# Graph network kernel: comparison weights in PSUM, and the first dense pass in three sets of blocks

### Which function is being tuned?

```python
edge_index = jnp.stack([src, dst])
h = jnp.maximum(_layernorm(x, axis=-1), 0.0)
x = x + _L0_gnn_ref(h, edge_index, ...)   # weights from an MLP of both ends of an edge
h = jnp.maximum(_layernorm(x, axis=-1), 0.0)
x = x + _L1_gnn_ref(h, edge_index, ...)   # two normalised segment sums
h = jnp.maximum(_layernorm(x, axis=-1), 0.0)
x = x + _L2_gnn_ref(h, src, dst, ...)     # one plain segment sum
h = jnp.maximum(_layernorm(x, axis=-1), 0.0)
x = x + _L3_gnn_ref(h, edge_index, ...)   # three normalised segment sums
```

### Which lines change?

The comparison's second tensor, bf16 in SBUF, is copied once as f32 into two PSUM banks that are free during the comparisons, and read from there. The first dense pass has three sets of blocks, each with its spare block, in place of two: the first ends at block 28 instead of 34.

```diff
-SETS = ((0, 34), (34, 49))
+SETS = ((0, 28), (28, 40), (40, 49))
 EARLIER = len(SETS) - 1
 SPARE = DB
 BLOCKS = DB + len(SETS)
...
-EARLY = [[], []]
+EARLY = [[], [], []]
...
+        ps_weight = ps[:, 2 * BANK:4 * BANK].rearrange("p (t e) -> p t e", t=RUN_TILES)
...
             nc.vector.tensor_copy(key_rows[:, :, :].rearrange("p c j -> p (c j)"), ps_keys).then_inc(key_rows_set, 1)
 
+            link(nc.vector.tensor_copy(ps_weight, first_weight[:, :, :]))
+
...
                 nc.vector.scalar_tensor_tensor(same[r % 2][:, 0:r + 1, :], key_row[:, n % KEYS, 0:r + 1, :], key[:, t:t + 1],
-                                               first_weight[:, RUN_TILES - 1 - r:RUN_TILES, :], ALU.is_equal, ALU.mult,
+                                               ps_weight[:, RUN_TILES - 1 - r:RUN_TILES, :], ALU.is_equal, ALU.mult,
                                                accum_out=count[:, batch % 2, r * S + i:r * S + i + 1]).then_inc(compared, 1)
```

### Where does the old version spend its time?

The page is one execution under the profiler, slowest core; times in us unless marked ns, Lnnn a source line. Parts: engine busy times, 40 slices in busy tenths (PEclk is TensorE's granted clock), DMA queues, the critical chain, the costliest instruction groups (busy, mean ns, idle before and its releaser), DMA issues.

```text
span 4825.7 us, 77607 instructions
## 1 busy us (share of the span) xinstructions
PE 3796.4 (79%) x24618; PEld 2622.9 (54%) x24618; DVE 2739.5 (57%) x11192; ACT 1132.0 (23%) x3386; POOL 1822.9 (38%) x1749
## 2 busy tenths in 40 slices
PE   3454445444456676629999999999999999999999
PEld 2333333333356566516666666666666666666665
DVE  6999989999989999822233434344433333332111
ACT  1222222222278888600000111111100000000000
POOL 4777777777777777777720000000000000000000
PEclk8555555555567767759999999999999999999999
DMA  5777777777655555215555555555555655555665
GB/s 134 251 235 232 225 241 232 226 241 232 188 132 138 138 138 139 53 52 183 176 179 168 175 179 175 161 167 167 168 166 189 193 187 180 192 190 181 198 200 163
DMA packets 393122, 864.14 MB, mean 179 GB/s; under 512 B 73964, under 2 KB 254652, under 8 KB 386204
## 3 DMA queue, kind: packets, MB, share of 16 engines
q1 hardware_dynamic: 318876, 769.66, 50.6%
q0 software_dynamic: 69312, 87.75, 7.2%
q10 hardware_dynamic: 4544, 1.77, 0.2%
HBM read 709.55 MB, written 149.43 MB: 178 GB/s over the span
## 4 chain that ended last, share of the span: by engine, by line
PE 56%; POOL 26%; issue 10%; DMA 5%; DVE 2%; SPq 0%; POOLq 0%; ACT 0%; DVEq 0%
PE ps L998 49%; POOL rows L640 17%; POOL adj L648 9%; DMA adj<-count,place 3%; PE ps L1032 2%; DMA rows<-table,src_of 1%; PE ps L1041 1%; PE ps L1008 1%; PE ps L984 1%; PE ps L1044 1%; PE ps L1021 1%; DMA h_rows<-rows 0%; DVE same L1260 0%; DMA spare_sum<-key_list 0%; SPq L512 0%
## 5 line engine op out<-in xcount | busy, mean ns | idle before, releaser
L998 PE MATMUL ps<-parts,halves 128*128 128x384 bf16 x14504 | 2465.8, 326 | 90.1 <-DMA halves<-adj 90.1
L998 PEld LDWEIGHTS ps<-parts,halves 128*128 128x128 f16 x14504 | 1420.2, 98 | 968.1 <-DMA halves<-adj 90.3
L640 POOL DMA_INDIRECT rows<-table,src_of x880 | 970.6, 1103 | 315.7 <-issue 261.3
L1457 DVE TENSOR_REDUCE summed_f<-ps 128x128 f32<-128x384 f32 x252 | 140.6, 558 | 1483.7 <-PE ps L1008 1392.2
L648 POOL DMA_INDIRECT adj<-count,place x832 | 827.0, 994 | 286.0 <-issue 239.5
L1260 DVE SCALAR_TENSOR_TENSOR same<-spare_sum,key,first_weight 128x128 bf16<-128x128 f32 (+3 forms) x832 | 673.8, 811 | 52.8 <-DMA spare_sum<-key_list 52.7
L923 PE MATMUL ps<-weight_parts,onehot_b 128*128 128x4 bf16 x880 | 130.8, 184 | 463.1 <-DVE weight_parts L1321 458.8
L909 PE MATMUL ps<-dst_mlp,onehot_t 128*128 x2640 | 367.3, 232 | 139.1 <-DVE pre L1294 111.5
L794 ACT COPY source_t<-ps 128x128 f32<-128x128 f32 x196 | 52.2, 266 | 1587.6 <-PE ps L1021 1587.6
L909 PEld LDWEIGHTS ps<-dst_mlp,onehot_t 128*128 128x128 bf16 x2640 | 274.5, 104 | 221.8 <-issue 161.3
L923 PEld LDWEIGHTS ps<-weight_parts,onehot_b 128*128 128x128 bf16 x880 | 91.4, 104 | 542.0 <-issue 520.6
(11 more groups left out here) (248 smaller groups left out, 3534.6 us busy)
## 6 DMA issues: line engine op xcount, KB each, us to landing
halves<-adj SPq DMA_DIRECT2D x296, 800.0 KB, 4.4
halves<-adj SPq DMA_DIRECT2D x296, 768.0 KB, 4.5
adj<-slot_of SPq DMA_DIRECT2D x51, 1568.0 KB
h_rows<-rows SPq DMA_DIRECT2D x220, 256.0 KB, 3.0
rows<-h_rows SPq DMA_DIRECT2D x220, 256.0 KB
spare_sum<-key_list SPq DMA_DIRECT2D x104, 512.0 KB, 5.7
low_row<-low_list SPq DMA_DIRECT2D x220, 128.0 KB
rows<-table,src_of POOLq DMA_INDIRECT x880
```

Source lines behind the costliest of these rows:

```text
L640: nc.gpsimd.indirect_dma_start(out=rows_0[:, g % RING, s, :], out_offset=None, in_=table[:, :], in_offset=bass.IndirectOffsetOnAxis(ap=src ...
L998: last = nc.tensor.matmul(ps_sum[u % 3], halves[:, n % AR, c - at, :], parts[q % 2][:, c, :, :].rearrange("p t d -> p (t d)"), start=(c == ...
```

### How long did it take before?

| what | value |
|---|---|
| time, median of 3 | 4823.45 us (4820.6 to 4828.68) |
| profiled execution: time / span | 4827.48 / 4825.7 us |
| busy: PE, DVE, ACT, POOL | 3796.4, 2739.5, 1132.0, 1822.9 us |
| gathers (L640) | 880, mean 1103 ns, 315.7 us idle before them, most of it issue |
| scatters (L648) | 832, mean 994 ns, 286.0 us idle before them, most of it issue |
| comparisons (L1260) | 832, mean 811 ns |
| PE waits for the halves of the first dense block (L998) | 90.1 us, once |

### What was expected?

GpSimd was taken to set the pace before the dense passes, with VectorE becoming the limit during the gathers. 4823 - 70 (gathers) - 71 (sets) = about 4682 us; predicted 4685 us, range 4635 to 4745.

### What happened to the run time?

Run time went down by 3.2%.

The changed kernel takes 4671.59 us (median of 8 runs, 4665.99 to 4674.59); before, timed beside it, takes 4826.55 us. The ratio is 0.9678, 95% interval 0.9668 to 0.9689: 155 us less. The profiled execution has a span of 4664.9 us against 4825.7, 160.8 us less. The forecast was 4685 us.

A forecast was written before the change was run, and what follows sets the result against it.

The forecast's parts named there:

- The mechanism: Before the dense passes: GpSimd sets the pace, SBUF comparisons stretch gathers; a PSUM operand ends most stretching, costing VectorE nothing.
- the gain of the edge stage: Gathers: three quarters of the 158 ns excess, 118 x 880 = 104 us, limited by VectorE; 70 us taken.
- the limit near 90 us: During the gathers VectorE, about 92% busy, becomes the limit near 90 us of gain.
- The sets: First dense pass: 71 us less, ending at 2549 instead of 2620 us, one more spare unit included.
- the wait of 90.1 us: TensorE's wait for the first set goes, except about 15 us.
- one more spare block: An added unit in the first dense pass, at 9.2 us a block.
- the 15 us: TensorE's remaining wait before the first set, while VectorE still writes the first source parts.
- The scatters needed for 34 blocks: 34 of 49 windows need 576 scatters; 28 need about 480, some 130 us earlier.
- The last set: TensorE reaches it at 2457 us, just when the last scatter, about 2450, has landed; 10 units, end at 2549.
- The way to the other side: Comparison with f32 PSUM operand 300 ns slower: 832 add 250 us, kernel ends at about 4912 us; slower 0.05.

### Why was the prediction right?

**The mechanism** came out as forecast. The prediction held that GpSimd sets the pace twice ahead of the dense passes, first with the gathers of the first layer (the edge stage) and then with the scatters into the adjacency; that VectorE's comparisons, with both tensors in SBUF, stretch the gathers; and that one operand in PSUM ends that at no cost to VectorE. The gathers fell from 1103 to 960 ns on average. With the same f32 weights in SBUF, and all else as after the change, they took 1098 ns and the kernel 4760.9 us instead of 4671.6. The comparison took 804 ns instead of 811. Before, 307 gathers that started inside a comparison took over 1.00 us; after, none did.

The Trainium skill states in "SBUF — State Buffer", section "Who interferes with whom", that a VectorE instruction with two SBUF inputs takes its second one through the read interface that it shares with GpSimd. The stretched gathers, which end 0.82 to 0.83 us after the comparison in which they started, agree.

**The main cause of the 155 us** is two causes of about equal size, in one chain. In the profiled executions the last comparison starts 85 us earlier (1242.9 us instead of 1327.7), since the comparisons no longer hold up the gathers, and TensorE is through with the first layer 85.9 us earlier (its last matmul there starts at 1974.6 us instead of 2060.5). It then starts the dense blocks at once, without the 90.1 us in which it waited for scatters, since the first set ends at block 28 and not at 34. Three things take some of it back. The third spare block costs 8.0 us, the time of its 49 matmuls in the chain of waits (start us, us, what):

```profile
2373.34 7.96 PE ps L1000 x49
```

Waits cost 5.7 us, nearly all for the first source parts (the bf16 pieces of the layer's input that VectorE still writes). About 1.6 us more go in the first dense blocks, where the granted clock was 1.00 of full speed until TensorE waited 4.4 us, 0.50 (the lower level, 1.2 GHz) from 1986.5 to 1989 us behind that wait, and 0.75 on average in the next 11 us; that the clock is the reason was not tested. In all, 85.9 + 90.1 - 8.0 - 5.7 - 1.6 = 160.7 us, and the span lost 160.8.

**The parts overlap.** With the weights in PSUM alone the kernel took 100 us less than before, with the three sets alone 65 us less. In the spans that is 104.9 + 70.1 = 175.0 us, where the whole change brought 160.8. With the old sets the faster gathers bring their whole 105 us, since the dense work waits for the scatters. With the new sets its start hangs on VectorE and TensorE: on top of them the weights bring 90.7 us of span, of which the earlier start of the dense blocks is 84.2 and shorter waits in them 5.6. On top of the weights, the sets bring 55.9 us of span.

**The term that was too small** was the gain of the edge stage, put at 70 us; it measured 85. The prediction took three quarters of the gathers' excess away, 118 ns each, saw that VectorE, 92% busy, would become the limit near 90 us, and then took 70 us without a reason for going below that limit. The gathers lost 143 ns each, nearly all of their excess, and the limit near 90 us was about right. Windows of the edge stage, before and after (PE, PEld, DVE, ACT, POOL busy us with counts, TensorE clock, DMA share, GB/s):

```profile
84.00:1230.00 1146.00, 565.93 (x4059) 411.62 (x4059) 1048.19 (x4267) 270.50 (x650) 888.07 (x806) 0.51 0.74 230
```

```profile
84.00:1230.00 1146.00, 606.16 (x4358) 442.50 (x4358) 1117.88 (x4587) 289.52 (x695) 844.48 (x880) 0.50 0.79 248
```

VectorE is busy for 1048 of the 1146 us before and for 1118 after: 98% of the time. In the edge stage it waited 52.7 us for the comparisons' keys and 33.0 us for gathered rows before, and 5.9 us for the keys and never for rows after. Now GpSimd waits for VectorE's `pre`, 52.7 us instead of 16.9. VectorE is the limit now, and the reason why the stage did not gain GpSimd's 105 us.

**The sets** were put at 71 us and measured 75 (161 less 86). The terms were the wait of 90.1 us, less about 15 us while VectorE writes the first source parts, less 9.2 us for one more spare block. These give 66 us. The sum came to 71 because it let the old pass start at 2151 us, at TensorE's first matmul, and counted the gain from 2146 us, where the load ahead of it begins; so some 5 us of the agreement are luck. In the trace the 15 us were 5.5 and the spare block 8.0. The scatters needed for 34 blocks were taken as 576, but the kernel waits for them in batches of 32, which makes 608, and 609 had started when the load was let through. This changed nothing: the 480 for 28 blocks, the last of which started at 1873.2 us, were there before TensorE was free. The last set was forecast to start 7 us behind the last scatter; the measured distance was 21.6 us (2373.3 against 2351.7). Without the cut at block 40 TensorE waited 91.3 us for that scatter, and the kernel took 4753.8 us, 82 more than with it.

**The way to the other side**, a comparison 300 ns slower with its operand in PSUM, did not happen: it was 7 ns faster.

### What carries over to other kernels?

Where GpSimd issues indirect DMAs and sets the pace, look at the longest VectorE operations with two SBUF tensors beside it: a constant operand that fits in idle PSUM banks may be moved there. The sign is that stretched gathers end a fixed time after such an operation. Where a consumer waits for a producer that runs on, cut the work so that the first part is ready when the consumer is free, and the last part begins when the producer ends; a cut costs its fixed work (here 8.0 us), and a missing one the whole wait (here 90.1 us ahead of the first set, or 91.3 us ahead of the last). Two changes that shorten the same chain do not simply add up, so measure each alone and both together.

### What was not expected of the hardware?

- The gather holds up none of the comparisons. The gather of 1.64 us that was stretched by one comparison ran on through 0.8 us of the next (that one started at 601.87 us, the gather ended at 602.69), and the second comparison took 1.14 us, as it does with its operand in PSUM. Over the whole trace before, the largest comparisons take 1275 ns on average whether they start inside a gather (90 of them) or not (14). A gather is held only if the comparison was already running: none of the 54 that started from 50 ns before to 70 ns behind a comparison's start took over 1.00 us. The Trainium skill says in "SBUF — State Buffer", section "SBUF: two separate sides", that whichever of the two starts first has the shared pair of ports for its whole instruction. For a comparison that starts inside a gather, the trace shows no such wait.
- VectorE's small copies are held up by gathers all the same. After the change, the 119 copies and casts of 128x4 that start 0.50 to 0.65 us behind a gather's start take 337 ns on average, and the 144 that start 0.10 to 0.50 us behind it 163 ns. The means of one cast show it (VectorE's lines from 200 to 1200 us, before and after). Other small operations got shorter, `new_weight` from 239 to 183 ns, so that in all VectorE was busy for 2736.8 us and not longer than before (2739.5):

```profile
L1318 DVE CAST weight_parts<-rest 128x4 bf16<-128x4 f32 x180 | 32.2, 179 | 0.0
```

```profile
L1322 DVE CAST weight_parts<-rest 128x4 bf16<-128x4 f32 x194 | 44.0, 227 | 0.0
```

- The scatters do not always take the same time, and the dense blocks that DMA reads beside them are not the main reason. From first to last start the 832 scatters took 1121.5 us in the whole change, 1111.7 us before, 1106.6 us with the old sets and the weights in PSUM, and 1101.5 us with two sets of 28 and 21 blocks. Of the 20 us between the slowest and the fastest, some 13 arose ahead of the dense work: 1.355 against 1.331 us from scatter to scatter up to TensorE's first dense block. In the whole change the scatters were no slower behind that point (1.340 us). The cause of the difference stays open.
